# Reordering the opening of a bidirectional state-space kernel: a second home for split inputs, tables shared with ScalarE, and constant products on TensorE

**Profiler page.** One profiled execution on the slowest core, in us unless ns is written; L12 is line 12 of the kernel. 1 busy time (PEld: TensorE's weight loads), 2 busy tenths in 40 slices (PEclk: granted clock), 3 DMA queues, 4 the chain that ended last, 5 costly groups with the idle time before them and its releaser, 6 DMA issues.

```text
span 583.4 us, 7107 instructions
## 1 busy us (share of the span) xinstructions
PE 528.1 (91%) x2316; PEld 420.0 (72%) x2316; DVE 459.8 (79%) x644; ACT 409.9 (70%) x706; POOL 448.0 (77%) x262
## 2 busy tenths in 40 slices
PE   3899999967999999999999999999999997887874
PEld 1677767646887888787887888778888775665752
DVE  8969899974679677998779777995799775964576
ACT  4645543518877888787878878778878778778671
POOL 7885885856888979697979888897869777978452
PEclk9989999977999999999999999999999999989899
DMA  6524323322441434252433433332432233231112
GB/s 218 214 74 144 133 102 126 116 101 73 144 145 46 172 131 157 73 181 108 150 140 144 146 124 124 136 122 99 156 108 109 108 109 108 94 122 42 68 72 108
DMA packets 20100, 70.71 MB, mean 121 GB/s; under 512 B 2400, under 2 KB 3424, under 8 KB 15712
## 3 DMA queue, kind: packets, MB, share of 16 engines
q1 hardware_dynamic: 20064, 70.27, 34.5%
HBM read 53.48 MB, written 16.78 MB: 120 GB/s over the span
## 4 chain that ended last, share of the span: by engine, by line
PE 58%; DVE 19%; POOL 11%; ACT 5%; issue 5%; DMA 1%; DVEq 0%; POOLq 0%; SPq 0%; ACTq 0%
PE py L376 8%; PE py L368 7%; PE py L370 7%; PE pu L348 7%; PE pu L338 7%; PE pu L343 7%; PE pf L411 6%; PE pf L406 6%; POOL rstd L761 3%; DVE stats L976 3%; PE pf L396 3%; POOL g L781 3%; DVE pu L954 3%; DVE mean_term L986 2%; POOL st_lo L754 2%
## 5 line engine op out<-in xcount | busy, mean ns | idle before, releaser
L368 PE MATMUL py<-st_hi,ct_hi 128*128 128x512 f32 x256 | 105.3, 411 | 9.8 <-ACT py L538 9.6
L559 ACT ACTIVATE g<-py 128x1024 f32<-128x1024 f32 x64 | 65.2, 1018 | 61.5 <-PE py L376 61.5
L781 POOL TENSOR_TENSOR g<-g,x_b 128x1024 f32<-128x1024 f32 x32 | 78.3, 2448 | 36.4 <-ACT g L559 36.4
L370 PE MATMUL py<-st_hi,ct_lo 128*128 128x512 f32 x256 | 102.7, 401 | 0.0
L768 POOL TENSOR_TENSOR s_lo<-g,s_hi 128x1024 fp32r<-128x1024 f32 x32 | 76.8, 2399 | 30.4 <-ACT s_hi L577 30.4
L781 POOL TENSOR_TENSOR g<-g 128x1024 f32<-128x1024 f32 x32 | 77.6, 2429 | 27.9 <-ACT g L559 27.9
L538 ACT ACTIVATE py<-x_b,d_sb 128x512 f32<-128x512 f32 x128 | 83.3, 682 | 9.3 <-DMA x_b<-x_dram 4.1
L926 DVE TENSOR_TENSOR prod<-pu,tab 128x1024 f32<-128x1024 f32 x32 | 39.2, 1225 | 62.6 <-PE pu L348 61.5
L338 PE MATMUL pu<-x_hi,bt_hi 128*128 128x512 f32 x256 | 82.9, 406 | 3.7 <-issue 2.7
L343 PE MATMUL pu<-x_hi,bt_lo 128*128 128x512 f32 x256 | 81.6, 400 | 3.7 <-DVE bt_lo L881 2.1
L348 PE MATMUL pu<-x_lo,bt_hi 128*128 128x512 f32 x256 | 81.3, 400 | 0.1
(11 more groups left out here) (129 smaller groups left out, 1026.2 us busy)
## 6 DMA issues: line engine op xcount, KB each, us to landing
x_b<-x_dram SPq DMA_DIRECT2D x32, 1024.0 KB, 5.0
x_a<-x_dram SPq DMA_DIRECT2D x32, 512.0 KB, 3.7
out_dram<-res SPq DMA_DIRECT2D x64, 256.0 KB, 2.1
g<-bt_dram SPq DMA_DIRECT2D x2, 512.0 KB, 5.7
g<-ct_dram SPq DMA_DIRECT2D x1, 1024.0 KB, 8.8
g<-wt_dram SPq DMA_DIRECT2D x1, 1024.0 KB, 7.7
par<-par_dram SPq DMA_DIRECT2D x1, 3.0 KB, 1.6
d_sb<-d_dram SPq DMA_DIRECT2D x1, 4.0 KB, 8.7
```

Of the source, the lines that this page charges most:

```text
L368: nc.tensor.matmul(py[:, k, :], ct_hi[:, 2 * d + c, P * h:P * h + P], st_hi[:, c, :], start=False, stop=False, skip_group_check=True)
L370: nc.tensor.matmul(py[:, k, :], ct_lo[:, 2 * d + c, P * h:P * h + P], st_hi[:, c, :], start=False, stop=False, skip_group_check=True)
L781: nc.gpsimd.tensor_tensor(total, total, other, ALU.add).then_inc(added, 1)
```

**Old kernel.**

| what | value |
|---|---|
| median of three runs | 583.57 us (583.5 to 586.42) |
| the profiled execution's own time, and its span | 585.45 us, 583.4 us |
| busy: PE, DVE, ACT, POOL | 91%, 79%, 70%, 77% |
| first product with B (L338) | 9.12 us |
| low part of the first weights starts (DVE L881) | 11.19 us |
| first product with the low part of x (PE L348) | 13.60 us |
| a pair of products, about 12.5 to 18 us | 0.85 us |
| a pair of products, about 18 to 28 us | 0.46 us |
| a pair of products, 32.39 to 34.95 us | 0.85 us |

**Reference program.**

```python
def _s5(x, log_real, imag, B_real, B_imag, C_real, C_imag, D, log_Delta):
    Lam = complex(-exp(log_real), imag)
    Lambda_bar = exp(Lam * exp(log_Delta))
    B_bar = ((Lambda_bar - 1.0) / Lam_safe)[:, None] * B_tilde
    Bu = x @ B_bar.T
    xs = associative_scan(_bin_op, (Lambda_bar, Bu), axis=1)   # x_t = Lambda_bar x_(t-1) + Bu_t
    ys = real(xs @ C_tilde.T) + D * x
    return gelu(ys)

x = layernorm(x + _s5(x, fwd) + flip(_s5(flip(x), bwd)))
w_ternary = clip(round(weight / mean(abs(weight))), -1, 1)
x = layernorm(x + (x @ w_ternary.T) * mean(abs(weight)))
```

**Patch.** Visits 1 and 3 get their own places for the high and low parts of x (in buffers that the feed-forward stage uses later), and visit 1 for x itself. The splits are assigned to other halves. Part of the table computation goes to ScalarE: the first multiplication and the absolute value; the subtraction of the quarter turn becomes a bias. The second direction's phases are finished between the first scan and its rotation. GpSimd no longer waits for the phases before the low part of the second weights. TensorE runs 14 products of constants at its start.

```diff
+        SECOND_HOME = (1, 3)
+        def x_of(i):
+            return (x_a_2 if i == 1 else x_a[:, :, :],
+                    *((x_hi_2, x_lo_2) if i in SECOND_HOME else (x_hi[:, :, :], x_lo[:, :, :])))
...
         def splits(q):
             if q < LEAD:
-                return q // 2 + 1 if q % 2 == 0 else None
+                return {0: 2, 2: 3, 6: 4, 8: 5}.get(q)
...
             load_for_visit(1)
             sp.dma_start(wt_raw, wt_d).then_inc(wt_loaded, 16)
+            load_for_visit(2)
...
+            def warm_up():
+                pe.wait_ge(over_h_ready, 1)
+                for _ in range(14):
+                    nc.tensor.matmul(pf[:, 1, 0:P], over_h[:, :], over_h[:, :], start=True, stop=True)
...
+            warm_up()
             prime()
             u_products(0, whole)
...
+            def first_phases():
+                act.wait_ge(angles_ready, 1)
+                for d in (F_, B_):
+                    nc.scalar.activation(phase[:, d, 0, :], st[:, d, :], ACT.Identity,
+                                         scale=th_hi[:, d:d + 1].bitcast(f32)).then_inc(phase_begun, 1)
             def tables(d):
                 act.wait_ge(phase_ready, d + 1)
+                nc.scalar.activation(phase[:, d, 1, :], phase[:, d, 0, :], ACT.Abs).then_inc(cophase_ready, 1)
                 nc.scalar.activation(tab[:, d, 1, :], phase[:, d, 0, :], ACT.Sin)
-                nc.scalar.activation(tab[:, d, 0, :], phase[:, d, 1, :], ACT.Sin, scale=-1.0).then_inc(sincos_ready, 1)
+                act.wait_ge(cophase_ready, d + 1)
+                act.wait_ge(half_pi_ready, 1)
+                nc.scalar.activation(tab[:, d, 0, :], phase[:, d, 1, :], ACT.Sin, scale=-1.0, bias=half_pi[:, :])\
+                  .then_inc(sincos_ready, 1)
...
             first_turn()
+            first_phases()
             weights_high(F_)
             x_high(0, 0)
             x_high(0, 1)
             weights_high(B_)
             tables(F_)
+            x_high(1, 0)
+            x_high(1, 1)
             out_weights_parts(F_)
+            out_weights_parts(B_)
             tables(B_)
-            out_weights_parts(B_)
+            abs_setup()
             out_weights_high(F_)
...
             gain_setup()
-
-            pool.wait_ge(phase_ready, 2)
             weights_low(B_)
+            x_low(1, 0)
+            x_low(1, 1)
             out_weights_turn(F_)
             constants_setup()
             out_weights_turn(B_)
...
-                for d in (F_, B_):
-                    ph, q = phase[:, d, 0, :], phase[:, d, 1, :]
-                    link(V.tensor_scalar(ph, jv[:, d, :], th_hi[:, d:d + 1].bitcast(f32), None, ALU.mult))
...
-                    link(V.scalar_tensor_tensor(out=q, in0=ph, scalar=-1.0, in1=ph, op0=ALU.mult, op1=ALU.max))
-                    V.tensor_scalar(q, q, float(np.pi / 2), None, ALU.subtract).then_inc(phase_ready, 1)
-                    if d == F_:
-                        first_lows()
+                whole_turns(F_)
+                phases(F_)
+                first_lows()
+                whole_turns(B_)
+            def whole_turns(d):
+                q = phase[:, d, 1, :]
+                link(V.tensor_scalar(q, st[:, d, :], theta[:, d:d + 1], 1 / TWO_PI, ALU.mult, ALU.mult))
+                link(V.tensor_scalar(q, q, MAGIC, MAGIC, ALU.add, ALU.subtract))
+            def phases(d):
+                ph, q = phase[:, d, 0, :], phase[:, d, 1, :]
+                dve.wait_ge(phase_begun, d + 1)
+                link(V.scalar_tensor_tensor(out=ph, in0=q, scalar=-PI_1, in1=ph, op0=ALU.mult, op1=ALU.add))
+                link(V.scalar_tensor_tensor(out=ph, in0=q, scalar=-PI_2, in1=ph, op0=ALU.mult, op1=ALU.add))
+                link(V.scalar_tensor_tensor(out=ph, in0=st[:, d, :], scalar=th_lo[:, d:d + 1], in1=ph,
+                                            op0=ALU.mult, op1=ALU.add))
+                V.tensor_scalar(ph, ph, PI_DOWN, -PI_DOWN, ALU.min, ALU.max).then_inc(phase_ready, 1)
...
                 if scan_of(q):
                     scan(q)
+                    if q == 0:
+                        phases(B_)
                     rotate_out(q)
-                if q == 2:
+                if q == 1:
                     thresholds_setup()
```

More of the change, by code:

```diff
@@ L198, in build @@
         over_h = sb("over_h", [P])
+        half_pi = sb("half_pi", [1])
         minus_half = sb("minus_half", [2])
@@ L216, in build @@
         exponent_ready = sem("exponent_ready")
-        phase_ready, sincos_ready = sem("phase_ready"), sem("sincos_ready")
+        angles_ready, phase_begun, phase_ready, cophase_ready, sincos_ready, half_pi_ready = map(sem, (
+            "angles_ready", "phase_begun", "phase_ready", "cophase_ready", "sincos_ready", "half_pi_ready"))
         abs_sums, mean_abs = sem("abs_sums"), sem("mean_abs")
@@ L220, in build @@
         setup_step, pool_step, scale_ready = sem("setup_step"), sem("pool_step"), sem("scale_ready")
-        xa_loaded, xb_loaded = ([sem(f"{n}_loaded_{k}") for k in range(2)] for n in ("xa", "xb"))
+        xa_loaded, xa_2_loaded, xb_loaded = ([sem(f"{n}_loaded_{k}") for k in range(2)] for n in ("xa", "xa_2", "xb"))
         x_hi_ready, x_lo_ready, x_used = sem("x_hi_ready"), sem("x_lo_ready"), sem("x_used")
@@ L263, in scan_of, with visit_before @@
             return HALVES[q].scan if 0 <= q < len(HALVES) else None
+        x_hi_2, x_lo_2 = (t[:, :, :, :].rearrange("p s h w -> p (s h w)").rearrange("p (h t) -> p h t", h=HB)
+                          for t in (s_hi, s_lo))
+        x_a_2 = g2[:, :, :, :].rearrange("p e k t -> p (e k) t")
+        SECOND_HOME = (1, 3)
+        def x_of(i):
+            return (x_a_2 if i == 1 else x_a[:, :, :],
+                    *((x_hi_2, x_lo_2) if i in SECOND_HOME else (x_hi[:, :, :], x_lo[:, :, :])))
+        def visit_before(i):
+            return max((k for k in range(i) if (k in SECOND_HOME) == (i in SECOND_HOME)), default=None)
         def splits(q):
             if q < LEAD:
-                return q // 2 + 1 if q % 2 == 0 else None
+                return {0: 2, 2: 3, 6: 4, 8: 5}.get(q)
             return (q + 1) // 2 if q % 2 and q + 1 < NV and (q + 1) // 2 > (LEAD - 1) // 2 + 1 else None
@@ L277, in load_for_visit @@
                 for e in range(2):
-                    if i:
-                        sp.wait_ge(x_lo_ready, 2 * (i - 1) + e + 1)
+                    if i > 1:
+                        sp.wait_ge(x_lo_ready, 2 * (i - 1 if i > 2 else 0) + e + 1)
                     h = slice(2 * e, 2 * e + 2)
-                    sp.dma_start(x_a[:, h, :], x_d[NK * b + ORDER[k], :, h, :]).then_inc(xa_loaded[e], 16)
+                    sp.dma_start(x_of(i)[0][:, h, :], x_d[NK * b + ORDER[k], :, h, :])\
+                      .then_inc((xa_2_loaded if i == 1 else xa_loaded)[e], 16)
             def load_for_scan(n):
@@ L322, in u_products @@
                 i, d = divmod(q, 2)
+                _, hi, lo = x_of(i)
                 if blocks[0] == 0:
@@ L337, in u_products @@
                     for c in range(2):
-                        nc.tensor.matmul(pu[:, d, c, :], bt_hi[:, h, 2 * d + c, :], x_hi[:, h, :],
+                        nc.tensor.matmul(pu[:, d, c, :], bt_hi[:, h, 2 * d + c, :], hi[:, h, :],
                                          start=(h == 0), stop=False)
@@ L342, in u_products @@
                     for c in range(2):
-                        nc.tensor.matmul(pu[:, d, c, :], bt_lo[:, h, 2 * d + c, :], x_hi[:, h, :],
+                        nc.tensor.matmul(pu[:, d, c, :], bt_lo[:, h, 2 * d + c, :], hi[:, h, :],
                                          start=False, stop=False)
@@ L347, in u_products @@
                     for c in range(2):
-                        mm = nc.tensor.matmul(pu[:, d, c, :], bt_hi[:, h, 2 * d + c, :], x_lo[:, h, :],
+                        mm = nc.tensor.matmul(pu[:, d, c, :], bt_hi[:, h, 2 * d + c, :], lo[:, h, :],
                                               start=False, stop=(h == HB - 1))
@@ L509, in x_high @@
             def x_high(i, e):
[L510 to L514, removed]
+                if i == 1:
+                    act.wait_ge(xa_2_loaded[e], 16)
+                else:
+                    act.wait_ge(xa_loaded[e], 16 * max(i, 1))
+                last = visit_before(i)
+                if last is not None and e == 0:
+                    act.wait_ge(x_used, last + 1)
+                elif last is not None:
+                    act.wait_ge(u_done, 2 * last + 2)
                 h = slice(2 * e, 2 * e + 2)
-                nc.scalar.activation(x_hi[:, h, :], x_a[:, h, :], ACT.Copy).then_inc(x_hi_ready, 1)
+                raw, hi, _ = x_of(i)
+                nc.scalar.activation(hi[:, h, :], raw[:, h, :], ACT.Copy).then_inc(x_hi_ready, 1)
             def states_high(n):
@@ L554, in gelu @@
                 else:
-                    if SECOND[s]:
+                    if not SECOND[s]:
+                        act.wait_ge(x_lo_ready, 4)
+                    else:
```

(19 more changed lines are left out.)

**Effect.** New time over old: 1.008, so slower.

The changed kernel takes 588.5 us (median of four runs, 588.38 to 589.11) against 583.54 us before (four runs, 583.45 to 586.42): a ratio of 1.008, 95% interval 1.0054 to 1.0106. The profiled execution was 588.38 us long, its span 586.6 us.

A forecast was written before the change was run, and what follows sets the result against it. Up to the third half-visit a relay binds: VectorE's rotations must free the bank before TensorE's third half starts. Third half 1.9 us later, slow pairs +0.6, later savings -1.1: +1.4 us, so 584.9 us, range 581.6 to 587.2.

The forecast's parts named there:

- The direction: Whole kernel: slower by 1.4 us, 0.2%; chance 0.68 of staying within 0.5%, 0.18 of slower by over 0.5%.
- the path: Opening: VectorE must finish the first scan's rotations before TensorE overwrites that bank, so the third half's start counts.
- The first half's products: Opening: with VectorE relieved of three operations, the first products end near 17.7 us instead of 20.6, about 2.9 us earlier.
- The later savings: Visits 2 and 3: moved splits remove TensorE's 0.9 us wait before 78.31 us and 0.2 us more, 1.1 us together.
- the phases' price beside GpSimd: Between first rotation and last state: phases take 1.9 times 2.67, 5.0 us, putting the third half at 32.5 us.
- the slow pairs' price: Third half: TensorE idles longer ahead of it, so slower pairs (0.85 us) cost about 0.6 us more.
- the base of the sum: Whole kernel: the +1.4 us was added to the median of about 583.5 us, giving 584.9.
- The way to the other side: Opening: warm-up holds full rate (16.5 us), phases uncontended (2.67 us), third half from 29.0 us, kernel 581.2 us; no chance given.

**Why the prediction was wrong in its size.**

The forecast was 584.9 us, 1.4 us more than before, in a range up to 587.2; the kernel took 588.5 us. The third half below is the third of the opening's half-visits of 512 steps, and slow pairs are TensorE's products 0.85 us apart instead of 0.46, at a granted clock of 1.2 instead of 2.4 GHz (0.50 from 30 to 38 us in the changed kernel). A GELU is ScalarE's activation of a result and serves as a mark further on.

**The main cause of the loss.** The change finished the second direction's phases between the first scan and its rotation, on the path that frees TensorE's bank, and let GpSimd add the output weights beside them. With the phases moved back ahead of the first rotation, and all else of the change kept, the kernel took 582.44 us instead of 588.5: 6.06 us. With the phases left there and GpSimd made to wait, it took 585.24. So by the medians 3.26 us are GpSimd's additions beside the phases, and 2.80 us the place of the phases on the path. The traces give nearly the same split: from the first rotation to the third half's products 9.89 us with the phases moved back, 12.50 with GpSimd waiting, 15.65 in the changed kernel.

**What held.** The direction (forecast +1.4 us, measured +4.96) and the path: VectorE's phases delay TensorE's third half. The first half's products were to end 2.9 us earlier; the first rotation started 2.71 us earlier (17.97 for 20.68). That closeness is in part luck, as the same products let it start between 16.85 and 19.07 us in three kernels that differ from the changed one only behind them. The later savings from making the high and low parts of visits 2 and 3 during other halves were put at 1.1 us. Between the end of the third half's products and the fifth GELU the first profile of before took 41.79 us (37.76 to 79.55) and the kernel after 40.75 (41.33 to 82.08): 1.04 us. TensorE's wait of 0.94 us at 78 us is gone; of the 1.04 us, 0.72 fall between the fourth and the fifth GELU, where it stood.

**First step that failed: the phases' price beside GpSimd.** I took 1.9 times their 2.67 us, 5.0 us; they stood for 5.99. The factor was set without a reason, below the 2.44 of the rows it named (a scan of 6.03 us beside GpSimd and of 2.47 without), and it treated the contention as a slower rate. The rows show whole waits instead: the operations that started during an addition of about 2.4 us ended 0.55 us behind it, and the one that started 0.10 us ahead of an addition ran in 0.69 us as alone. With 42 more products of constants in TensorE's idle stretch, the first phase operation started 0.32 us later in the profiled execution and yet ended at 26.03 us, as against 26.00. The Trainium skill, page "SBUF — State Buffer", section "Who interferes with whom", states this as a rule: VectorE and GpSimd share one pair of ports under an exclusive lock, a VectorE instruction with two SBUF inputs contends for it with a GpSimd instruction that reads SBUF, and the order of issue decides which of them blocks. By that rule, the trace agrees: one phase operation per addition was held, 2.06 and 2.71 us for 0.69 and 0.75, and where VectorE was first, the addition took 2.79 us for 2.35. So the third half started at 33.62 and not at 32.5. The first half's lag (17.97 for 17.7) had little part in that, since the end of the additions set the end of the phases: in that same execution the rotation started at 18.29 and the third half at 33.68.

**Second step that failed: the slow pairs' price, and the base of the sum.** I added 0.6 us for slow pairs, as the difference to the profile that I had. That profile already held some in its third half (7.19 us), and it was of an execution of 585.45 us, while the sum was added to the median of about 583.5. In a second execution of the kernel before (582.76 us) the third half took 5.55 us, and after the change 7.71. Against the first the term is 0.5 us, near the forecast; against the second it is 2.2 us. With those constants in TensorE's idle stretch the slow pairs of the third half went and the kernel fell by 1.6 us, to 586.9. The miss of 3.6 us is thus about 1.1 us at the start of the third half, 1.9 us of the base, and 0.7 us behind the fifth GELU, for which the sum had no term.

**The sum against that second execution** of the kernel before. The start of the third half moved by 3.55 us (30.07 to 33.62) and its length by 2.16. From its end to the fifth GELU the kernel after was 1.21 us shorter (40.75 for 41.96). That is 4.50 us at the fifth GELU (77.58 to 82.08), of the 4.96 us between the medians. The spans of these two executions differ by 5.9 us. The other 1.4 us go with the clock's course: the difference is 4.56 us at the 11th GELU (121.77 and 126.33) and 6.75 at the 13th (137.37 and 144.12), behind a pause of TensorE of 4.4 us in both. There the granted clock was 0.50 from 126 to 130 us in the kernel after, and 0.88 from 122 to 126 us in the kernel before. At the last GELU it is 7.17 us (529.50 and 536.67). By the end 1.3 us are taken back; in that stretch it was in the kernel before that the clock was lower (0.66 from 570 to 575 us, against 1.00 from 570 to 582 us after). Why it took these courses was not tested.

**The way to the other side** (full rate in the first half and phases at 2.67 us) was put at a third half from 29.0 us and 581.2 us in all; its own terms, 1.6 us at that start and 1.1 us later, come to 580.8. It needed GpSimd out of the way. With GpSimd made to wait, one execution did show both (first rotation at 16.85, phases 2.83 us, third half from 29.35) and took 583.90 us. What the forecast left out is the slow third half: 8.38 us from 29.35 to 37.73.

**What the rest of the change is worth.** With the phases moved back the changed kernel stands 1.1 us below the kernel before (582.44 and 583.54), with an interval of the ratio that reaches 1.0. So a small gain is likely, and not shown beyond doubt.

**What to carry to other kernels.**

Before an operation is moved "behind" another, ask whether the new place lies between a result and the engine that waits for it; here an idle stretch of 4.1 us on the same engine stood free a little earlier, and using it made 6 us. Price VectorE operations with two SBUF inputs beside GpSimd by whole instructions: here one of 0.7 us that started beside an addition of 2.4 us ended only behind it, while multiplications that read one operand from PSUM kept their 1.22 us. A wait that looks needless may be what keeps such operations apart. Where one profiled execution lies 2 us off the timed median, its stages are no safe base for a sum of that size.

**What the runs showed of the hardware.**

TensorE's clock took different courses in the same opening. Four kernels (the changed one and its three edits) have the same products up to the first rotation, and what feeds these is the same. Yet in one execution of each the rotation started at 17.97, 19.07, 16.85 and 18.29 us. The two extremes follow, by time stretch; the columns are the stretch in us, its length, then busy time and count of PE, weight loads, VectorE, ScalarE and GpSimd, TensorE's granted clock as a share of 2.4 GHz, DMA share and GB/s. First the kernel whose GpSimd waits:

```profile
8.00:14.00 6.00, 4.28 (x15) 2.66 (x16) 5.79 (x9) 4.74 (x7) 5.46 (x8) 1.00 1.04 406
14.00:20.00 6.00, 4.70 (x21) 3.56 (x21) 3.11 (x4) 5.52 (x8) 5.51 (x10) 1.00 1.03 419
```

Then the kernel with the phases moved back:

```profile
8.00:14.00 6.00, 4.67 (x11) 2.82 (x12) 5.86 (x10) 4.84 (x7) 5.45 (x8) 0.66 1.03 395
14.00:20.00 6.00, 5.42 (x18) 3.95 (x17) 3.42 (x5) 4.37 (x6) 5.51 (x10) 0.77 1.03 419
```

In the first the clock stayed at 2.4 GHz through the pauses behind the warm-up; in the second the means of 0.66 and 0.77 say that it stood at 1.2 GHz for a part of both stretches. The two executions of the kernel before differ there too: their pairs are 0.85 us apart until 18.03 us in one and until 17.17 us in the other. As the granted clock is recorded as 1.00 in that stretch of both, these rows leave open why. The Trainium skill, page "TensorE: Matmul & The Clock Gate", section "What's actually happening", says that the number of slow products at the start of one kernel varies from run to run; these rows agree. Later in the opening of the kernel before, slow pairs stood in the third half in one execution and in the second half in the other, which made 1.64 us in the third (7.19 and 5.55).
